# A graph network on one core: the attention output divided, biased, rectified and added by GpSimd during the weigh stage, and a table of ends transferred beside the decode

## What was changed

GpSimd takes the four closing operations of the attention layer for the first four turns, 10 tiles (1280 elements a partition) at a time, while the weigh stage goes on with the next turn. VectorE makes the reciprocals of a turn's 10 sums at step 8 of the next turn. Behind the stage VectorE does the same for the last 9 tiles alone. Apart from this, the transfer of the table to memory and its reading back are both put into the block of the decode, on SyncE.

```diff
-            ("sync", lambda e, _: e.dma_start(hit_ends, ends_i), 16),
         ])
...
         with nc.Block() as block:
+            @block.sync
+            def _(e):
+                e.dma_start(hit_ends, ends_i).then_inc(s_x, 16)
+                e.wait_ge(s_x, 48)
+                e.dma_start(ends_row, hit_ends.rearrange("d g -> (d g)").unsqueeze(0)).then_inc(s_x, 16)
+                e.wait_ge(s_x, 64)
...
-        run([("sync", lambda e, _: e.dma_start(ends_row, hit_ends.rearrange("d g -> (d g)").unsqueeze(0)), 16),
-             ("vector", lambda e, _: e.memset(ends_row[:, BUCKETS - 1:BUCKETS], HITS + AHEAD), 1),
+        run([("vector", lambda e, _: e.memset(ends_row[:, BUCKETS - 1:BUCKETS], HITS + AHEAD), 1),
...
+                    def invert(r):
+                        a, n = turns[r]
+                        e.wait_ge(s_evac, r + 1)
+                        total = s["rden"][:, a:a + n]
+                        e.tensor_scalar(total, total, 1e-16, None, op0=ALU.add).then_inc(s_inverse.sem, 1)
+                        e.wait_ge(s_inverse.sem, s_inverse.at + 2 * r + 1)
+                        e.reciprocal(total, total).then_inc(s_inverse.sem, 1)
...
+                        if q == 8 and work[n][0] > 0:
+                            invert(work[n][0] - 1)
...
+                @block.gpsimd
+                def _(e):
+                    for r, (a, n) in enumerate(on_pool):
+                        done = s_tidy.at + 4 * r
+                        here = h[:, a:a + n, :]
+                        e.wait_ge(s_inverse.sem, s_inverse.at + 2 * r + 2)
+                        e.tensor_tensor(here, here, s["rden"][:, a:a + n].unsqueeze(2).broadcast_to(tiles(n)), ALU.mult).then_inc(s_tidy.sem, 1)
+                        e.wait_ge(s_tidy.sem, done + 1)
+                        e.tensor_tensor(here, here, row["L1_gnn_bias"][:, :].unsqueeze(1).broadcast_to(tiles(n)), ALU.add).then_inc(s_tidy.sem, 1)
+                        e.wait_ge(s_tidy.sem, done + 2)
+                        e.tensor_scalar(here, here, 0.0, None, op0=ALU.max).then_inc(s_tidy.sem, 1)
+                        e.wait_ge(s_tidy.sem, done + 3)
+                        e.tensor_tensor(x[:, a:a + n, :], x[:, a:a + n, :], here, ALU.add).then_inc(s_tidy.sem, 1)
+                    e.wait_ge(s_tidy.sem, s_tidy.at + 4 * len(on_pool))
...
-            run([("vector", lambda e, _: e.tensor_scalar(s["rden"][:, :], s["rden"][:, :], 1e-16, None, op0=ALU.add), 1),
-                 ("vector", lambda e, _: e.reciprocal(s["rden"][:, :], s["rden"][:, :]), 1),
-                 ("vector", lambda e, _: e.tensor_tensor(h[:, :, :], h[:, :, :], s["rden"][:, :].unsqueeze(2).broadcast_to(tiles()), ALU.mult), 1),
-                 ("vector", lambda e, _: e.tensor_tensor(h[:, :, :], h[:, :, :], row["L1_gnn_bias"][:, :].unsqueeze(1).broadcast_to(tiles()), ALU.add), 1),
+            rest_at, rest_n = turns[-1]
+            rest_sum, rest_h = s["rden"][:, rest_at:TILES], h[:, rest_at:TILES, :]
+            run([("vector", lambda e, _: e.tensor_scalar(rest_sum, rest_sum, 1e-16, None, op0=ALU.add), 1),
+                 ("vector", lambda e, _: e.reciprocal(rest_sum, rest_sum), 1),
+                 ("vector", lambda e, _: e.tensor_tensor(rest_h, rest_h, rest_sum.unsqueeze(2).broadcast_to(tiles(rest_n)), ALU.mult), 1),
+                 ("vector", lambda e, _: e.tensor_tensor(rest_h, rest_h, row["L1_gnn_bias"][:, :].unsqueeze(1).broadcast_to(tiles(rest_n)), ALU.add), 1),
...
-                    e.scalar_tensor_tensor(part(x, 0, NODES), part(h, 0, NODES), 0.0, part(x, 0, NODES), ALU.max, ALU.add).then_inc(relay_baton.sem, 1)
+                    e.scalar_tensor_tensor(x[:, rest_at:TILES, :], rest_h, 0.0, x[:, rest_at:TILES, :], ALU.max, ALU.add).then_inc(relay_baton.sem, 1)
```

More of the change, by code:

```diff
@@ L1688, in attention @@
             s_mild, s_power, s_exp, s_weight = sem("weigh_mild"), sem("weigh_power"), sem("weigh_exp"), sem("weigh_weight")
+            s_inverse, s_tidy = build_free.pop(), free_signals.pop(0)
+            on_pool = [turn for turn in turns[:-1]]
             s_pe, s_turn, s_evac = sem("weigh_pe"), sem("weigh_turn"), sem("weigh_evac")
```

## The computation

```python
def _L1_gnn_ref(x, edge_index, W, att_src, att_dst, bias):
    h = x @ W
    e = leaky_relu((h @ att_src)[src] + (h @ att_dst)[dst], 0.2)
    e_exp = jnp.exp(e - segment_max(e, dst)[dst])
    denom = segment_sum(e_exp, dst)
    alpha = e_exp / (denom[dst] + 1e-16)
    out = segment_sum(alpha[:, None] * h[src], dst)
    return jax.nn.relu(out + bias)
...
x = x + _L1_gnn_ref(jnp.maximum(_layernorm(x), 0.0), ...)
h = jnp.maximum(_layernorm(x), 0.0)
```

## Where the time went without the edit

| | us |
|---|---|
| time, median of 3 | 7857.8 |
| the profiled execution: its time, its span | 7846.96, 7845.1 |
| weigh stage, 4464 to 5197: length, VectorE busy, TensorE busy, ScalarE busy, GpSimd busy | 733.0, 707.4, 600.0, 610.2, 0.0 |
| granted TensorE clock in the weigh stage | 1.00 |
| behind it on VectorE: + 1e-16, reciprocal | 0.19, 0.47 |
| multiply, bias, rectify and add (6272 elements a partition each) | 6.69, 6.69, 6.69 |
| the layer norm's statistics on VectorE | 9.57 |

### Profiler output for the unedited kernel

The page is one execution under the profiler, slowest core; times in us unless marked ns, Lnnn a source line. Parts: engine busy times, 40 slices in busy tenths (PEclk is TensorE's granted clock), DMA queues, the critical chain, the costliest instruction groups (busy, mean ns, idle before and its releaser), DMA issues. The chain is left out here.

```text
span 7845.1 us, 125434 instructions
## 1 busy us (share of the span) xinstructions
PE 5711.2 (73%) x34027; PEld 3835.3 (49%) x34027; DVE 5776.2 (74%) x14388; ACT 2890.7 (37%) x6390; POOL 2771.5 (35%) x2848
## 2 busy tenths in 40 slices
PE   4777777777756676667740388869999977777779
PEld 4555555555532222222220277744455566666669
DVE  6888888888869998776769999981102277777779
ACT  0222222222237778545530288850000033333312
POOL 0577777777762260000000000000000066666643
PEclk9666766556669999899975699989999999999989
DMA  3233333333347766399949766638777777777776
GB/s 112 86 104 104 104 104 104 101 104 104 104 90 174 175 176 178 118 361 412 377 172 423 296 215 215 214 110 271 246 248 253 220 194 196 201 200 201 199 154 216
DMA packets 1025359, 1498.36 MB, mean 191 GB/s; under 512 B 110297, under 2 KB 701678, under 8 KB 1011260
## 3 DMA queue, kind: packets, MB, share of 16 engines
q1 hardware_dynamic: 764484, 1183.12, 46.5%
q0 software_dynamic: 85536, 167.71, 8.2%
q10 hardware_dynamic: 174682, 139.54, 6.4%
HBM read 1070.80 MB, written 419.13 MB: 190 GB/s over the span
## 5 line engine op out<-in xcount | busy, mean ns | idle before, releaser
L798 POOL DMA_INDIRECT bucketed<-arena,wide x1563 | 1526.7, 977 | 729.6 <-issue 714.1
L2302 PE MATMUL psum<-wide,arena 128*128 x4160 | 802.1, 333 | 300.7 <-DVE arena L2353 295.0
L2215 POOL DMA_INDIRECT arena<-table,src_i x832 | 813.7, 978 | 458.7 <-PE psum L2316 281.4
L2302 PEld LDWEIGHTS psum<-wide,arena 128*128 128x128 f32 x4160 | 650.2, 204 | 441.1 <-issue 375.1
L993 PE MATMUL psum<-arena 128*128 128x512 bf16 x2304 | 656.4, 416 | 287.3 <-DVE arena L938 220.8
L686 PE MATMUL psum<-w_edge,arena 128*128 128x256 f32 x1568 | 839.0, 634 | 0.0
L2353 DVE TENSOR_SCALAR arena<-wide,tile_first 128x128 f32 x2080 | 520.9, 298 | 300.6 <-ACT psum L2254 139.3
L1759 PE MATMUL psum<-sums,arena 128*128 128x129 f32 x4802 | 602.8, 281 | 140.5 <-DVE arena L1749 140.5
L691 PE MATMUL psum<-arena 128*128 128x49 bf16 x1568 | 351.6, 224 | 471.3 <-ACT wide L715 409.6
L938 DVE TENSOR_SCALAR arena<-sums 128x512 bf16<-128x512 int16 x2304 | 671.7, 361 | 0.0
L715 ACT CAST wide<-psum 49x49 f16<-49x49 f32 x1568 | 311.0, 198 | 966.1 <-PE psum L693 801.6
(11 more groups left out here) (501 smaller groups left out, 11805.0 us busy)
## 6 DMA issues: line engine op xcount, KB each, us to landing
arena<-halved SPq DMA_DIRECT2D x441, 384.0 KB, 3.7
arena<-adjacency SPq DMA_DIRECT2D x98, 1568.0 KB, 7.8
adjacency<-wide SPq DMA_DIRECT2D x588, 256.0 KB
arena<-adjacency SPq DMA_DIRECT2D x196, 640.0 KB, 3.9
arena<-adjacency SPq DMA_DIRECT2D x111, 768.0 KB, 7.9
halved<-arena SPq DMA_DIRECT2D x147, 384.0 KB, 7.8
wide<-bucketed ACTq DMA_DIRECT2D x208, 256.0 KB
arena<-bucketed SPq DMA_DIRECT2D x416, 128.0 KB
```

The costliest lines, as they stand in the source:

```text
L798: e.indirect_dma_start(bucketed, bass.IndirectOffsetOnAxis(ap=places[k][0:size, c:c + 1], axis=0), rows[k][0:size, c, :], None).then_inc(s ...
L2215: e.indirect_dma_start(ring[:, k, c, :], None, table, bass.IndirectOffsetOnAxis(ap=src_i[:, chunk:chunk + 1], axis=0)).then_inc(s_got[k], 16)
L2302: e.matmul(flat[:, ds((chunk & 3) * 512 + 2048, P)], lhsT=hot[:, i % 8, :], rhs=table_in[:, ds(tile * P, P)], start=False, stop=True, skip ...
```

## Timing with the edit

Run time stayed within half a per cent, up by 0.27%.

The changed kernel takes 7880.6 us (median of 9 runs, 7869.18 to 7887.34) against 7858.47 us of the kernel before in the same sessions (9 runs, 7850.95 to 7867.19). The ratio is 1.0027 with a 95% interval of 1.0017 to 1.0037: about 22 us slower (13 to 29).

What follows compares the result with a forecast made beforehand. VectorE was taken to set the pace in the weigh stage. Savings of 20.5 us against 1.5 us of reciprocals and 37 us of GpSimd work gave +18 us, or 7876 us, range 7856 to 7890 us.

Steps and rivals of the forecast that it cites:

- work on VectorE sets the pace: Weigh stage: VectorE's two operations of a step take 1551 and 1484 ns, idle before them only 22.0 and 0.8 us.
- the two engines exclude each other: Weigh stage: GpSimd's operations and VectorE's with two on-chip inputs cannot run together, so GpSimd's 37 us are taken from VectorE.
- GpSimd's work: Weigh stage: 16 added GpSimd operations, 9.3 us a turn, 37 us in four turns.
- the multiply: GpSimd in the weigh stage: a tensor_tensor of 1280 elements, about 2.6 us, from 1039 ns for 512 elements.
- the one-input maximum: GpSimd in the weigh stage: the maximum of 1280 elements, perhaps 1.5 us.
- the other two: GpSimd's remaining two operations of a turn in the weigh stage, tensor_tensor of 1280 elements, about 2.6 us each.
- The small reciprocals on VectorE: Weigh stage: four pairs of small reciprocal operations added on VectorE, about 1.5 us with their waits.
- The savings behind the stage and at the decode: Behind the weigh stage three operations shrink, saving 16.4 us plus some 0.3; decode about 4 us; 20.5 us in all.
- the forecast +18: Whole kernel: -20.5 + 1.5 + 37 = +18 us, or 7876 us.

## Looking back

### Why the prediction was right, and what it did not see

The main cause of the slowdown is that GpSimd's sixteen closing operations stop VectorE, which has hardly any idle time in the weigh stage (busy for 707.4 of 733.0 us before the change). In the changed kernel this stage takes 773.2 us from the first to the last start of VectorE's first operation; with GpSimd's operations left out it takes 734.1 us, so they cost 39.1 us; four pairs of reciprocals on VectorE cost another 1.5. The change saves only 16.1 us behind the stage and 3.9 us at the decode. That makes +20.6 us, and the kernel is slower by 22 us.

Step by step:

- The prediction said that work on VectorE sets the pace and that the two engines exclude each other, read from one row: an operation of 49 elements on GpSimd that lasted 6.90 us beside VectorE's 6.69 us. This was right. In each burst of the changed kernel four VectorE operations of 1.35 to 1.55 us became 3.30 to 4.19 us. With memsets of the same size in place of GpSimd's operations none was longer than 1.55 us. The kernel before shows the other side of it: in the norm's statistics, which have one input, VectorE took 9.57 us for 49 operations, one every 0.19 us with or without a product of GpSimd beside it, while these products of 512 elements took their usual 1.04 us. So, as far as these runs show, it takes a GpSimd operation that reads and a VectorE operation with two inputs, both from on-chip memory.
- The Trainium skill, SBUF — State Buffer, section "Who interferes with whom", says that a "DVE instruction with two SBUF inputs contends with a GpSimd instruction that reads SBUF", and not with one that only writes. The kernel with memsets in place of GpSimd's operations agrees (longest first weigh operation 1.554 us), and so do the stretched operations of the changed kernel.
- GpSimd's work was put at 9.3 us a turn and 37 us in all; measured 9.84 in the first turn, and 39.1 in all. Its parts were off in both directions: the multiply took 1.9 us from VectorE where 2.6 was said, the one-input maximum 2.55 us where 1.5 was said, and the other two 2.7 where 2.6 was said. That the sum came out was in part luck. The maximum's price had no row behind it; it was a guess.
- The small reciprocals on VectorE were put at 1.5 us; with GpSimd's operations left out the stage was 1.5 us longer than before.
- The savings behind the stage and at the decode were put at 20.5 us, measured 16.1 + 3.9 = 20.0. Operations of 1152 elements take 1.36 us where scaling 6.69 gave 1.23.
- The sum of these, 40.6 - 20.0 = +20.6 us, is near the forecast +18 and the measured +22. That nearness is partly luck, for two more terms were not in the forecast. The stage early in the program that scatters the edges by GpSimd's indirect transfers is 17 us longer in every kernel that has GpSimd's reading operations in the weigh stage (means of 2031.5 in three traces against 2014.8 in six). And the stage that sums the near edges took 218.6 us in the changed kernel; the three traces with the old attention part have 229.9, 229.5 and 216.1 us there, so the change gains 7 us in the mean, and 11 us against the two longer ones. The unchanged kernel gave the longest and the shortest of the three, so this term is in part a matter of the execution.
- The terms close well between changed kernels. The changed kernel stands 22.1 us above before and the one without GpSimd's operations 33.1 us below, a distance of 55 us; their traces differ by 39.1 us in the weigh stage and 18.8 in the scatter stage, 58 us. With the same closing work on VectorE inside the stage the kernel was 14.3 us below before, 18.8 us above the one without the work; the weigh stage accounts for 20.5 us.
- Against the kernel before they close less well: 20.6 + 16.7 - 6.6 = +31 us by the traces, +22 us (13 to 29) by the times. All six kernels with the new attention part come out 7 to 10 us faster than their terms say. The parts between the scatter and the weigh stage vary by 19 us between executions (2208.0 to 2227.4 us from the last start in one to the first in the other, 2211.8 and 2227.4 in two of the same kernel), and three traces of kernels with the old attention are too few to say how often their stage of the near edges is long. This rest stays open, as does the cause of the longer scatter stage.

### What to carry to other kernels

An engine with no busy time in a stage is not free capacity: look at what its work shares with the engine that sets the pace. An operation that looks far too long for its size beside another engine's long one, as 6.90 us for 49 elements, may be a wait, and hints at which pairs exclude each other; replacing the operation by one that only writes tests it. Where two engines exclude each other, ask which of them does the work for less: here, in the same place, VectorE did it for 20.5 us (three operations a turn, rectifying and adding in one) and GpSimd for 39.1 (four a turn). The fastest of the kernels with the whole computation was the one that left GpSimd out (7837.13 us, 0.9981 of before). But moving VectorE's own work into a stage that VectorE paces gains nothing by itself: that kernel has 22.0 us more in the weigh stage for 15.8 us less behind it.

### What the hardware showed that was not expected

- GpSimd's indirect transfers in the scatter stage took 988 to 989 ns instead of 977 to 980 in all three traces of kernels that had reading GpSimd operations added 2200 us later in the program. The cause was not found.
- The sums of the near edges ran in either of two steady rhythms of VectorE and GpSimd, 445 and 473 ns for the same VectorE operation, and the unchanged kernel before showed both, with 13.8 us between them in the stage (229.9 and 216.1).
- Cutting GpSimd's operations in two lowered VectorE's loss from 39.1 to 30.2 us. Most of it is the one-input maximum: two halves cost VectorE 0.8 us, one whole operation 2.55 us, although GpSimd's own work on it takes as long (3.59 and 3.30 us). Why was not found.
